# Layer 2 of a four-layer kernel in one stage: projections of the values for all heads at once, branch and adapter products inside the attention loop, output product in its tail

## The chip, the cores and the metric

The kernel runs on all eight NeuronCores of one Trainium2 chip. Four cores share one of two sequences of 512 tokens. Each of the four computes layers 0 to 2 for the whole sequence, and layer 3 for its own 128 tokens only; the cores exchange nothing. The metric is the time on the device in microseconds (us) of the slowest core. A core has the engines TensorE (PE), ScalarE (ACT), VectorE (DVE) and GpSimd (POOL); SyncE (SP) only starts transfers, and ACT starts some.

## What is computed

Every layer adds to x the product of an attention-like mixer and the silu of a branch, both on the layer-normed x. The change concerns layer 2 alone:

```
xn = layernorm(x)                                   # (2, 512, 512)
q, k, v = xn@Wq.T+bq, xn@Wk.T+bk, xn@Wv.T+bv        # 32 heads of 16
s = softmax(causal(q@k.T / 4)) @ v                  # per head
s = s @ Wo.T + bo
g = silu(xn@weight.T + bias + adapter(xn))          # adapter: rank 16, chosen by sequence
x = x + s * g
```

Layer 0 has the same attention with 32 query heads over one shared key and value head, and a mixture of eight dense experts as its branch. Layer 1 is a retention with a gate, layer 3 a small attention.

## The kernel before

All matrices are 128 partitions by 512 columns. A product in near-fp32 precision is made of three passes: each operand is split into a high part (written by ACT as fp32r) and a low part (the difference, on DVE or POOL), and `product` (L87) runs high x high, high x low and low x high for each of the four chunks of 128 rows: 12 matmuls, lines L92, L93, L94. `xnT_high` and `xnT_low` hold the turned, layer-normed x.

A `Stage` owns buffers and semaphores; when it ends, the semaphores are cleared and all engines meet at a barrier. Layer 2 is four stages in a row: `layernorm` "ln2", `attention` (L280), `adapted_gate` (L1545), and then `layernorm` "ln3" of layer 3.

`attention` works on 32 heads as 16 pairs in 4 groups of 8 heads. Per group it projects queries, keys (`turned_product`, 12 matmuls of 512 columns each) and values (`value_product`: four token tiles of 12 matmuls with 128 columns, 48 in all). Queries and keys are split by `high` (ACT, L676) and `low` (DVE, L750), stored to DRAM three times each by SP (`store_queries`, `store_keys`, L409 to L419) and read back pair by pair (`load_pair`, L432, L435) in the layout that packs the three passes into one matmul of 64 rows.

The order of work is written out by hand. A loop runs over turns n = -2 to 16. In turn n PE scores the columns of pair n (`cols`, L588, in three rounds r), scores the rows of pair n+2 for its maxima (`rows` L565, with the causal mask L571), and weighs the values of pairs before (`values`, L605). DVE takes the row maxima (L770) and transposes them (L778), SP moves them into the query buffer (`load_maxima`, L439), ACT takes exponentials (L685), POOL zeroes the masked corner (`select`, L504). PE's projections of group g stand in the turns n = 4g-6 (queries), 4g-4 (keys), 4g-1 (values), ahead of round 2, all through PSUM bank 7. SP takes its transfers in one queue in program order: `load_maxima`, `load_pair`, next weights, finished parts (`parts`), query or key stores, normalization loads, one chunk of the branch's weights (L2819, L2821).

When a group's heads are done, their numerators and denominators go through DRAM and are divided (`norm` on POOL). The last quarter of the heads is finished in the next stage by `LastHeads` (store L258, fetch L262, reciprocal L267).

`adapted_gate` splits the dense weights and `wo` (L1631 high, L1587 low), runs the dense product for four token tiles (48 matmuls), the adapter product (12), the first tile of the output product, the adapter's second factor with the bias as plain fp32 matmuls (L1622), and the other three output tiles. ACT makes tanh (L1635) and half (L1636) of the branch; DVE makes the silu (L1674); POOL multiplies the output bias by it (L1647) and adds it to x (L1649); DVE gates and adds (`gate_x`, L828 to L831).

Layer 0 (`mix_and_experts`, L863) is written otherwise: one stage, experts' products spread over the attention loop, output product after the last value product. Its lines for the same operations are L1189 (rows), L1212 (columns), L1227 (values), L1351 (parts), L1416, L1531 and L1533 (last heads), L1420 (tanh).

## Time and profile before

| | us |
|---|---|
| median of 3 runs | 1081.93 |
| lowest, highest | 1077.9, 1146.51 |
| profiled execution | 1075.08 |
| its span, slowest core | 1073.3 |
| spans of the eight cores | 1055.4 to 1073.3 |
| PE busy in the span | 896.4 (84%) |
| DVE, ACT, POOL busy | 601.2, 455.1, 430.8 |

The profile is of one execution, on the slowest core. Times in the rows count from the start of the span. "Releaser" is what ended an engine's idle time. Matmuls overlap, so the steps between starts tell the pace, not their durations. Layer 2 lies from about 774 us (its layernorm) to 1007 us.

### The profile page before, as it was taken

What the parts mean: (1) busy time and instruction counts of PE and PEld (TensorE: products, weight loads), DVE (VectorE), ACT (ScalarE), POOL (GpSimd) and SP (SyncE); (2) the same over time, 40 slices, a digit from 0 to 9 for tenths busy, and PEclk for the clock granted to TensorE, in tenths of its full rate; (3) what the DMA queues carried; (4) which work ended last, traced back from release to release, by engine and by line L of the source; (5) the groups of instructions that cost most, each with busy time, mean ns of one, the idle gap of its engine ahead of it and who ended that gap; (6) DMA issues with size and microseconds to landing.
All of it is one profiled execution on the core that took longest, in us unless ns stands there. A gap on an engine that the chain in (4) does not pass through costs nothing. (4 is left out here: it accounts for less than half of the span.)

```text
span 1073.3 us, 13952 instructions; the slowest of 8 cores (1055.4 to 1073.3 us)
## 1 busy us (share of the span) xinstructions
PE 896.4 (84%) x4768; PEld 667.3 (62%) x4768; DVE 601.2 (56%) x1102; ACT 455.1 (42%) x939; POOL 430.8 (40%) x434
## 2 busy tenths in 40 slices
PE   4999979976679999998999999969566679768687
PEld 3866646655557777776877676756455446536447
DVE  4565545354568494939495857752625344434733
ACT  3344434543354636454554546353322234253132
POOL 1244446632656564545565554540020221252310
PEclk8899989997899999999999999989767689788865
DMA  6545433303373323232324242400044564322010
GB/s 153 165 110 138 106 102 99 108 30 111 93 132 87 91 62 89 67 98 79 98 62 107 49 108 69 99 1 1 23 145 151 142 192 136 118 80 79 0 25 10
DMA packets 50118, 97.04 MB, mean 90 GB/s; under 512 B 7488, under 2 KB 8256, under 8 KB 49952
## 3 DMA queue, kind: packets, MB, share of 16 engines
q1 hardware_dynamic: 46592, 85.66, 28.2%
q10 hardware_dynamic: 3456, 10.49, 4.2%
q8 instruction: 39, 0.64, 0.2%
q14 instruction: 31, 0.25, 0.1%
HBM read 82.03 MB, written 17.10 MB: 92 GB/s over the span
## 5 line engine op out<-in xcount | busy, mean ns | idle before, releaser
L2333 POOL TENSOR_TENSOR ret_wl<-mix_pieces,ret_wh 128x512 fp32r<-128x512 f32 x116 | 150.4, 1319 | 83.4 <-ACT ret_wh L2226 83.4
L2407 DVE SCALAR_TENSOR_TENSOR ret_dec<-ret_rows,mix_lw,ret_limit 128x128 f32<-128x128 f32 x128 | 102.4, 859 | 10.9 <-DMA ret_rows<-decay_rows 10.5
L92 PE MATMUL banks<-xnT_high,ret_wh 128*128 128x512 f32 x196 | 87.3, 445 | 7.2 <-DVE ret_wl L1823 4.0
L2226 ACT ACTIVATE ret_wh<-mix_pieces 128x512 fp32r<-128x512 f32 x116 | 68.5, 623 | 46.2 <-PE banks L94 19.6
L94 PE MATMUL banks<-xnT_high,ret_wl 128*128 128x512 f32 x196 | 79.5, 405 | 0.0
L93 PE MATMUL banks<-xnT_low,ret_wh 128*128 128x512 f32 x196 | 79.4, 405 | 0.0
L92 PE MATMUL banks<-ret_wh,ret_yh 128*128 128x512 f32 x128 | 54.8, 428 | 24.3 <-DVE ret_yl L2442 24.3
L770 DVE TENSOR_REDUCE l_mcol<-banks 128x2 fp32r<-128x1024 f32 (+1 forms) x64 | 49.7, 810 | 45.0 <-PE banks L571 45.0
L685 ACT ACTIVATE l_probs<-banks 128x1024 f32<-128x1024 f32 (+1 forms) x48 | 41.4, 880 | 69.7 <-PE banks L588 69.7
L2347 POOL TENSOR_TENSOR ret_qT<-ret_rope_a,ret_rope_b 128x512 f32<-128x512 f32 x32 | 42.9, 1340 | 67.2 <-DVE ret_rope_b L2423 51.7
L1344 ACT ACTIVATE l_probs<-banks 128x1024 f32<-128x1024 f32 (+1 forms) x48 | 41.8, 878 | 62.2 <-PE banks L1212 62.2
L494 POOL TENSOR_TENSOR l_wl<-mix_w,l_wh 128x512 fp32r<-128x512 f32 x12 | 15.3, 1287 | 124.8 <-ACT l_wh L666 124.8
L1101 POOL TENSOR_TENSOR mixed<-mixed,l_acted 128x512 f32<-128x512 f32 x28 | 36.3, 1296 | 68.8 <-ACT l_acted L1332 68.8
L92 PE MATMUL banks<-ret_wh,xnT_high 128*128 128x512 f32 x144 | 62.7, 436 | 0.0
L1441 DVE TENSOR_REDUCE l_mcol<-banks 128x2 fp32r<-128x1024 f32 (+1 forms) x64 | 50.1, 812 | 19.2 <-PE banks L1195 18.7
L2242 ACT ACTIVATE ret_half_gate<-banks 128x512 f32<-128x512 f32 x36 | 21.5, 596 | 86.4 <-PE banks L94 74.1
L93 PE MATMUL banks<-ret_wl,xnT_high 128*128 128x512 f32 x144 | 57.5, 399 | 0.0
L94 PE MATMUL banks<-ret_wh,xnT_low 128*128 128x512 f32 x144 | 57.3, 398 | 0.0
L92 PE MATMUL banks<-mix_we_high,xnT_high 128*128 128x512 f32 x128 | 54.9, 429 | 0.0
L2508 DVE SCALAR_TENSOR_TENSOR ret_rn<-banks,ret_rinv,ret_silu 128x128 f32<-128x128 f32 x128 | 35.8, 340 | 33.5 <-ACT ret_rinv L2308 33.3
L94 PE MATMUL banks<-ret_wh,ret_yl 128*128 128x512 f32 x128 | 53.1, 415 | 0.0
L93 PE MATMUL banks<-ret_wl,ret_yh 128*128 128x512 f32 x128 | 52.9, 413 | 0.0
(363 smaller groups left out, 2374.7 us busy)
## 6 DMA issues: line engine op xcount, KB each, us to landing
mix_pieces<-in_l_gw SPq DMA_DIRECT2D x36, 256.0 KB
l_qp<-l_q SPq DMA_DIRECT2D x32, 256.0 KB, 4.1
mix_pieces<-in_l_q SPq DMA_DIRECT2D x32, 256.0 KB
mix_pieces<-in_l_wo SPq DMA_DIRECT2D x32, 256.0 KB
ret_rows<-decay_rows SPq DMA_DIRECT2D x32, 256.0 KB, 5.0
mix_we_raw<-in_l_we ACTq DMA_DIRECT2D x14, 512.0 KB, 5.8
l_q<-l_qh SPq DMA_DIRECT2D x16, 256.0 KB
l_kp<-l_k SPq DMA_DIRECT2D x16, 256.0 KB, 3.9
```

Of the source, the lines that this page charges most:

```text
L92: pe.matmul(out, lh, rh, start=(start and c == 0), stop=False)
L93: pe.matmul(out, lh, rl, start=False, stop=False)
L94: last = pe.matmul(out, ll, rh, start=False, stop=(stop and c == n - 1))
L685: act.activation(probs[:, m % PS, :, off:off + widths[r]], ps[:, b:b + 2, 0:widths[r]], ACT.Exp, scale=SCALE).then_inc(exp_done, 1)
L770: last = dve.reduce_max(mcol[:, m % 2, i:2 * NT:NT], ps[:, b:b + 2, off:off + size], AX.X)
L1101: pool.tensor_tensor(f[:, t, :], f[:, t, :], acted[:, i % 2, :], ALU.add).then_inc(summed, 1)
L1344: act.activation(probs[:, m % PS, :, off:off + widths[r]], ps[:, b:b + 2, 0:widths[r]], ACT.Exp, scale=SCALE).then_inc(exp_done, 1)
L1441: last = dve.reduce_max(mcol[:, m % 2, i:2 * NT:NT], ps[:, b:b + 2, off:off + size], AX.X)
L2226: act.activation(parts(p)[0], w[:, i % RING, :], ACT.Copy).then_inc(w_high, 1)
L2333: pool.tensor_tensor(low_part, w[:, i % RING, :], f32(high_part), ALU.subtract).then_inc(w_low, 1)
L2347: pool.tensor_tensor(out, ra[:, (c - 1) % 2, :], rb[:, (c - 1) % 2, :], ALU.add).then_inc(roped, 1)
L2407: last = dve.scalar_tensor_tensor(out=dec[:, s % 2, h, :], in0=rows[:, s % ROWS, h, :], scalar=lw[:, t, c:c + 1], in1=limit[:, :], op0=ALU ...
```

## The change

`attention`, `adapted_gate` and `LastHeads` go; one function, `mix_and_branch`, does both in one stage, inside an outer stage that holds the weights. What it computes is the same.

- The values of all 32 heads are projected at once: per token tile 12 matmuls with 512 columns. Three tiles come ahead of the loop, the fourth in it. `wv` comes as four chunks of 256 KB, loaded in the layernorm.
- `BranchWeights` passes 13 chunks (4 of `wv`, the adapter's, 4 dense, 4 of `wo`) through four raw buffers. ACT starts the later loads, from its own queue, and splits the high parts; POOL makes the low parts (DVE two of them, ahead of the loop).
- A product is placed by its sub-turn s = 3(n+2)+r: `PAIR_USES`. Queries and keys of group g go into the same turn, 4g-5. The adapter product stands in turn 1, the dense tiles in turns 2, 5, 9, 11, each with its bias matmul. ACT keeps half of each in `mixed`.
- SP stores queries and keys of a group in one go (`store_group`, turns 0, 4, 8). The pads are written in turns before.
- The output product follows the last value product, chunk by chunk; its last chunk waits for the last heads. Division by logarithm and exponential, as for the other groups, in place of the reciprocal. The gating's operations are those of before.
- The rows' choice matrix `sel` is loaded in turn 8, the layer-3 weights in "ln3".

```diff
-class LastHeads:
...
-def attention(core, name, first, oh, ol, last_heads, shared_kv, biased, load_ahead):
...
-def adapted_gate(core, name, oh, ol, last_heads, wo_in, w, w_in, load_ahead):
...
+class BranchWeights:
+    Z, DENSE, OUT, COUNT = 4, 5, 9, 13
...
+def mix_and_branch(core, name, first, bw, sel, sel_in):
...
+    PAIR_USES = {0: ("v", 3), 1: ("q", 1), 2: ("k", 1), 4: ("z", 0), 6: ("d", 0), 7: ("q", 2), 8: ("k", 2), 10: ("d", 1),
+                 13: ("q", 3), 14: ("k", 3), 17: ("d", 2), 20: ("d", 3)}
+    CHUNK_AT = {4: 5, 6: 6, 8: 7, 10: 8, 43: 9, 45: 10, 47: 11, 49: 12}
+    SPLIT_AT = {9: 2, 20: 3}
...
+        def use_at(s):
+            return PAIR_USES.get(s // 2) if s % 2 else None
+        def kept_at(s):
+            return PAIR_USES.get(s // 2 - 1) if s >= 2 and s % 2 == 0 else None
...
+        @block.sync
+            store_pads(0)
+            load_w(1)
+            store_group(0)
+            for m in range(PG):
+                load_pair(m)
+            for n in range(-LEAD, NP + 1):
+                if 0 <= n + LEAD - 1 < NP:
+                    load_maxima(n + LEAD - 1)
+                if PG <= n + LEAD + 1 < NP:
+                    load_pair(n + LEAD + 1)
...
+                if n in (0, 4, 8):
+                    store_group(n // 4 + 1)
...
+        @block.tensor
+            turned_product(0, 0)
+            turned_product(0, 1)
+            for t in range(3):
+                value_product(t)
+            pe.wait_ge(mask_made, 1)
+            last_use = ("q", 0)
+            for n in range(-LEAD, NP):
+                for r in range(3):
+                    if n >= 0:
+                        cols(n, r)
+                    if n + LEAD < NP:
...
+                        rows(n + LEAD, r)
+                    if r < 2:
+                        for quad, j in values_at(n)[r:r + 1]:
...
+                            values(quad, j)
+                    use = use_at(3 * (n + LEAD) + r)
+                    if use:
+                        pe.wait_ge(*emptied(last_use))
...
+            for quad, j in values_at(NP):
+                values(quad, j)
+            for c in range(KC):
+                pe.wait_ge(*low_of(bw.OUT + c))
...
+                    pe.wait_ge(o_low, c + 1)
...
+                for t in range(NT):
...
+                    last = product(pe, ps[:, OUT_BANKS[t], :], [(oh[:, c, t * P:(t + 1) * P], ol[:, c, t * P:(t + 1) * P])],
+                                   [(bw.high[:, c, :], bw.low[:, c, :])], start=(c == 0), stop=(c == KC - 1))
...
+        @block.scalar
+            split_high(0, 0)
+            split_high(0, 1)
+            for q in range(KC):
+                chunk(q)
+            high(0, 0)
+            high(1, 0)
+            for q in range(KC, 2 * KC):
+                load_chunk(q)
...
+            act.activation(oh[:, G - 1, :], num[:, :], ACT.Copy).then_inc(o_high, 1)
+            act.wait_ge(pv_done, NQ)
+            for t in range(NT):
+                act.activation(th[:, t // 2, t % 2, :], half[:, t, :], ACT.Tanh).then_inc(tanh_done, 1)
```

Three places as the order of instructions shows them, before and after. First PE's row scores, columns and products at the end of turn 0. `l_kp`, `l_qp` are the key and query buffers, `l_wh` the split projection weights. Before:

```order
L565 MATMUL banks<-l_kp,l_qp 128x384 x2
L565 MATMUL banks<-l_kp,l_qp 128x128 x2
L571 MATMUL banks<-l_maskr 128x256 x4
L92 MATMUL banks<-xnT_high,l_wh 128x512
L93 MATMUL banks<-xnT_low,l_wh 128x512
L94 MATMUL banks<-xnT_high,l_wl 128x512
```

The changed kernel, at the same place and into turn 1 (`heads_chunk_high` is the split adapter weight):

```order
L1316 MATMUL banks<-l_kp,l_qp 128x384 x2
L1316 MATMUL banks<-l_kp,l_qp 128x128 x2
L1322 MATMUL banks<-l_maskr 128x256 x4
L1339 MATMUL banks<-l_qp,l_kp 128x256 x2
L1316 MATMUL banks<-l_kp,l_qp 128x256 x2
L1322 MATMUL banks<-l_maskr 128x128 x4
L1339 MATMUL banks<-l_qp,l_kp 128x512 x2
L1316 MATMUL banks<-l_kp,l_qp 128x512 x2
L1322 MATMUL banks<-l_maskr 128x128 x4
L92 MATMUL banks<-xnT_high,heads_chunk_high 128x512
```

The key product of group 1 has left turn 0 for the turn before it; the adapter product stands after round 0 of turn 1.

Second SP's queue from the first maxima to the loads of pair 4. Before:

```order
L439 DMA l_qp<-l_mrow 2x4x128 [waits l0_parts_stored0] x2
L416 DMA l_k<-l_kh 8x16x512 [waits l0_biased_done]
L417 DMA l_k<-l_kh 8x16x512
L419 DMA l_k<-l_kl 8x16x512 [waits l0_acted_done]
L2819 DMA mix_w_dense<-in_l_w 128x512
L439 DMA l_qp<-l_mrow 2x4x128 [waits l0_parts_stored0]
L432 DMA l_qp<-l_q 128x512 [waits l0_kv_split,l0_parts_in]
L435 DMA l_kp<-l_k 128x512 [waits l0_out_done]
```

After (semaphores are reused, so their names are those of layer 0):

```order
L1161 DMA l_qp<-l_mrow 2x4x128 [waits l0_o_high]
L1136 DMA l_q<-l_qh 8x16x512 [waits l0_q_in0]
L1137 DMA l_q<-l_qh 8x16x512
L1139 DMA l_q<-l_ql 8x16x512 [waits l0_q_in1]
L1141 DMA l_k<-l_kh 8x16x512 [waits l0_max_in2]
L1142 DMA l_k<-l_kh 8x16x512
L1144 DMA l_k<-l_kl 8x16x512 [waits l0_max_in3]
L1161 DMA l_qp<-l_mrow 2x4x128 [waits l0_o_high]
L1155 DMA l_qp<-l_q 128x512 [waits l0_q_in3,l0_step]
L1157 DMA l_kp<-l_k 128x512 [waits l0_k_projected]
```

The query stores, which stood two turns earlier, now lie directly ahead of the key stores; the weight chunk is gone from this queue.

Third PE at the loop's end. Before, the value products of the last two pairs, the stage's end and the dense product:

```order
L605 MATMUL banks<-l_probs,l_vaug 32x384 x4
L605 MATMUL banks<-l_probs,l_vaug 32x256 x4
L66 UNCONDITIONAL_BRANCH
L1603 UNCONDITIONAL_BRANCH
L92 MATMUL banks<-gate_wh,xnT_high 128x512
L93 MATMUL banks<-gate_wl,xnT_high 128x512
```

After:

```order
L1356 MATMUL banks<-l_probs,l_vaug 32x384 x4
L1356 MATMUL banks<-l_probs,l_vaug 32x256 x4
L92 MATMUL banks<-heads_chunk_high,l_oh 128x512
L93 MATMUL banks<-heads_chunk_low,l_oh 128x512
L94 MATMUL banks<-heads_chunk_high,l_ol 128x512
```

The output product (`l_oh`, `l_ol`: the split attention result) takes the place of the boundary and the dense product.

## Rows read from the trace of the kernel before

**Rows 1.** Busy time by stretch: first row names the columns, (x) counts instructions

```profile
core 6: us, PE busy (x) PEld busy (x) DVE busy (x) ACT busy (x) POOL busy (x), PEclk, DMA share, GB/s
782.00:808.00 26.00, 14.43 (x74) 12.52 (x76) 3.97 (x7) 5.88 (x9) 7.67 (x6) 0.70 0.54 173
821.60:959.30 137.70, 106.01 (x840) 71.86 (x841) 59.40 (x120) 53.10 (x70) 37.22 (x76) 0.81 0.42 128
1033.00:1073.00 40.00, 33.34 (x116) 25.10 (x116) 12.51 (x29) 8.72 (x22) 2.54 (x2) 0.51 0.02 7
58.90:214.40 155.50, 137.54 (x948) 93.31 (x944) 81.60 (x155) 75.65 (x113) 79.06 (x107) 0.97 0.40 112
140.00:180.00 40.00, 33.65 (x236) 22.69 (x237) 19.86 (x38) 20.82 (x31) 21.81 (x29) 0.87 0.34 96
222.00:234.00 12.00, 11.77 (x51) 9.11 (x49) 4.74 (x7) 8.78 (x14) 3.19 (x3) 1.00 0.10 38
```

**Rows 2.** Groups by line, 821.6 to 959.3: busy, mean ns | idle before, releasers

```profile
L588 PE MATMUL banks<-l_qp,l_kp 64*128 64x512 f32 (+3 forms) x128 | 24.8, 431 | 17.0 <-DMA l_qp<-l_mrow 15.6 <-DVE l_mcol L770 1.3
...
L565 PE MATMUL banks<-l_kp,l_qp 64*128 64x512 f32 (+3 forms) x112 | 19.9, 392 | 13.6 <-issue 8.3 <-ACT l_probs L685 4.8 <-DMA l_kp<-l_k 0.5
```

**Rows 3.** Groups by line on PE, layer 0's loop, 58.9 to 214.4

```profile
L92 PE MATMUL banks<-mix_we_high,xnT_high 128*128 128x512 f32 x96 | 40.9, 426 | 0.0
...
L92 PE MATMUL banks<-xnT_high,l_wh 128*128 128x512 f32 x8 | 3.4, 423 | 0.0
```

**Rows 4.** PE in order of time: start, us, line, operation, [idle before <-releaser]

```profile
807.45 0.80 PE L565 MATMUL banks<-l_kp,l_qp 64*128 64x512 f32 x2 [7.75 <-DMA l_kp<-l_k]
...
821.64 0.79 PE L588 MATMUL banks<-l_qp,l_kp 64*128 64x512 f32 x2 [5.05 <-DMA l_qp<-l_mrow]
...
837.25 0.79 PE L588 MATMUL banks<-l_qp,l_kp 64*128 64x512 f32 x2 [3.81 <-DMA l_qp<-l_mrow]
...
840.74 0.79 PE L565 MATMUL banks<-l_kp,l_qp 64*128 64x512 f32 x2 [2.70 <-issue]
```

**Rows 5.** In order of time, second stage: first loads of two products, bias matmuls

```profile
982.17 0.19 PEld L92 LDWEIGHTS banks<-xnT_high,gate_wzh 128*128 128x128 f32 x1
...
984.97 0.19 PEld L92 LDWEIGHTS banks<-gate_wh,mix_oh 128*128 128x128 f32 x1
...
987.96 3.59 PE L1622 MATMUL banks<-gate_zw,gate_zT 128*128 128x512 f32 x8
```

**Rows 6.** The chain that ended last: start, us, what (512, then 128 columns)

```profile
1022.33 0.43 PE banks L93
...
1027.52 0.11 PE banks L92
```

**Rows 7.** In order of time: last copy, POOL's first, gate's last, next layernorm

```profile
963.27 0.60 ACT L738 ACTIVATE mix_parts<-banks 128x512 f32<-128x512 f32 x1 [2.57 <-PE banks L605]
...
990.97 1.28 POOL L1647 TENSOR_TENSOR gate_biased<-gate_th,gate_bo 128x512 f32<-128x512 f32 x1 [18.50 <-DVE gate_th L1674]
...
1006.05 0.69 DVE L831 BATCH_NORM_STATS2 stats<-x_sb 128x6 f32<-128x512 f32 x1
...
1007.71 0.38 DVE L178 BATCH_NORM_AGGREGATE ln_mean_var<-stats 128x2 f32<-128x6 f32 x4 [0.97 <-PEq L69]
```

**Rows 8.** In order of time, layer 0's tail: last copy, last low split, tanh

```profile
216.84 0.60 ACT L1351 ACTIVATE l_parts<-banks 128x512 f32<-128x512 f32 x1 [0.35 <-PE banks L1227]
...
227.82 0.69 DVE L1533 TENSOR_TENSOR l_ol<-l_o,l_oh 128x512 fp32r<-128x512 f32 x1 [0.70 <-ACT l_oh L1416]
...
229.10 0.63 ACT L1420 ACTIVATE l_probs<-mixed 128x512 f32<-128x512 f32 x1
```

**Rows 9.** In order of time: key split, last key store, load of pair 4's keys

```profile
828.41 0.69 ACT L676 ACTIVATE l_kh<-banks,l_qkb 128x512 fp32r<-128x512 f32 x1 [3.63 <-PE banks L94]
...
830.43 0.67 SPq L419 DMA_DIRECT2D l_k<-l_kl  x1
...
837.81 0.33 SPq L435 DMA_DIRECT2D l_kp<-l_k  x1
```

1136 lines of the change are left out of this document (505 added, 631 removed).

## Prediction, made before the changed kernel was run

> **What bounds the kernel now.** I read the busy time by stage first. The layer-2 stretch runs from 782.5 us to 1006.7 us. Its attention loop, from the first column scores at 821.6 to the last value products at 959.3, takes 137.7 us, in which PE is busy 106.0 us at a granted clock of 0.81 [rows 1]. The layer-0 loop does the same 16 turns of attention in 155.5 us, at 0.97, but holds 24 expert products and 2 query products besides [rows 1, 3]. So layer 2 loses time to waits and to a low clock, and not to work.
>
> Second, the groups by line: in the layer-2 loop PE stood idle 17.0 us before its column scores, 15.6 of it for the DMA that brings the row maxima, and 13.6 us before its row scores, 8.3 of it in pair loads that the view calls "issue" [rows 2]. Third, PE in order of time shows where. The loop starts at 807.45, when the first keys land; it stops 5.05 us at 821.64, 3.81 us at 837.25, 2.70 us at 840.74 [rows 4]. There are seven such stops in all, 15.6+8.3 = 23.9 us: one before turn 0, the others in pairs around turns 2, 6 and 10, where a new group of four pairs begins. After them the clock is at its lower level, 1.2 GHz, and a 512-column matmul steps every 0.43 us instead of 0.23 at 2.4 GHz [rows 5, 6].
>
> Fourth, the tail. The last value product ends where ACT copies it, 963.27. After that come a stage boundary, the weight splits, the dense product, the output product and the gating, to 1006.05+0.69 = 1006.74: 43.5 us [rows 7]. In layer 0 the output product and the gating lie in the attention's own stage [rows 8].
>
> **The change, part by part.**
>
> *Work on PE.* One product of twelve 512-column matmuls takes (984.97-982.17) = 2.80 us at the full clock, 12x0.43 = 5.1 us at the low one [rows 5, 6]. A value product of a group in the old form is 48 matmuls of 128 columns: 48x0.11 = 5.3 us at full clock [rows 6]. It becomes 12 of 512, 2.8 us; 10 us of PE work disappear over four. Into the loop come the adapter product (2.8) and four dense products with one fp32 bias matmul each. Four of those took 3.59 us, 0.9 each, so 3.7 per dense product [rows 5].
>
> *Prologue, up to the loop's start.* PE does three value products of 2.8 instead of one of 5.3, +3 us, in a wait for keys that is 7.75 us long [rows 4]: nothing. The four weight chunks in the layernorm lie under it. But ACT issues four more chunks (1 MB) right after the first keys are split, beside the key stores and the first pair loads. In this stretch DMA moves 173 GB/s at a share of 0.54 [rows 1]; 1 MB costs 1/0.173 = 6 us if it queues wholly in front, nothing if the free share takes it all. I take +2.5, nearer to the free share, since the last of that megabyte need not be ahead of the first pair; bounds 0 and 6. The Trainium skill (DMA: Bandwidth & Descriptors, Issuing engines are not separate DMA queues) has it that transfers started by different engines interleave on the same 16 DMA engines, so ACT's queue buys no separate lane; by it alone I would take the 6 us end. No row here separates the two.
>
> *Start of the loop to the first column scores.* Now 14.2 us, with a query product (4 us, between the two levels) and a wait of 5.05 for the first maxima [rows 4]. After: the fourth value product, the query and the key product of group 1, 5.1+2.8+2.8 = 10.7 us, in place of these 9. +1.5 us, and no less than 0 nor more than 4 if the clock is up or down throughout; the key product has left the loop for it.
>
> *The loop.* What one turn of attention costs with its ordinary waits I take from layer 0: (155.5 - 26x2.80)/16 = 5.17 us [rows 1, 3, 5]. Left in the loop are q2, k2, q3, k3 and the adapter (5x2.80 = 14.0) and four dense ones (14.7): 82.7+14.0+14.7 = 111.4. Before it was 137.7: -26.3. Bounds: from below PE's own busy time in layer 0, (137.5-72.8)/16 = 4.0 a turn, 93.4 us. From above before's own turn with all its stalls, (137.7 - 5x2.8 - 3x5.3)/16 = 6.7: 136.
>
> *Why the stalls should go.* Now SP's queue stands in a wait for the key split of turn 0, 4 or 8, and the maxima of the next turns are queued behind it. ACT splits the keys from 828.41, the last store is issued at 830.43, the keys are stored at 837.81 and the pair's rows start at 840.74: 12.3 us, with a turn and a half to hide them [rows 4, 9]. After, the key product lies at the end of turn -1, 3 or 7. The next group's rows come after one turn without a product (5.2) and one with (8.0 to 8.9), 13.2 to 14.1 us. What is late next: the six stores now leave in one burst of 1.5 MB, where three stores and a chunk (1 MB) took 7.4 us to land [rows 9]; in that proportion 11 us, hence 0.5 to 4 us of stall at each of three groups. But the query stores leave before the key split is done. I take 1 us each, +3.
>
> *Splits and halves.* The eight later chunks are split on ACT and POOL within the loop, 0.7 us each on ACT, as its key split [rows 9], and 1.3 on POOL, as its bias multiplication [rows 7]. POOL was busy 37.2 us of 137.7, ACT 53.1 [rows 1]: hidden. If ACT's cover failed (turn 0 holds two chunks, two DMA issues and a key split beside its exponentials) it would be some 1 us once.
>
> *Tail.* From the copy of the last value product: layer 0 needs 229.10-216.84 = 12.3 us to its first tanh, with the same DMA round trip, logarithm, exponential and split [rows 8]. Tanh 0.63 and a silu of 0.69 after it: POOL starts at +13.6. From POOL's first bias multiplication to the stage's end it is 1006.74-990.97 = 15.8 us [rows 7], the same operations after as before. 29.4 in place of 43.5: -14.0. The output product is 4x2.8 us; its last quarter waits for the last low split, 228.51-216.84 = +11.7, and ends at +14.5, under POOL. Bounds: if POOL did not matter, the four gatings on DVE, 4x3x0.69 from +12.4, would end at +20.7, -22.8; if the round trip through DRAM took 4 us more than in layer 0, -10. The value products before it run warm, 216.84-214.4 = 2.4 us instead of 963.27-959.3 = 4.0: -1.6 [rows 1, 7, 8]. One more stage exit: a whole one costs 1007.71-1006.74 = 0.97, part of it shared, +0.5, bounds 0 and 1 [rows 7]. The layer-3 weights (512 KB) are now issued in the layernorm, 12 us before their use: nothing; uncovered some 3 us at 173 GB/s.
>
> **Sum.** +2.5 +1.5 -26.3 +3 -14.0 -1.6 +0.5 = -34.4 us. The profiled execution took 1075.08 us (span 1073.3), hence 1040.7. The median of the runs shown is 1081.93, the lowest 1077.9; beside the middle of these three, about 1078, I say 1044.
>
> **Rivals.**
>
> *The stops stay (1060).* The burst lands late, PE stops at the three groups and falls to the low clock. For it: before's stores needed 7.4 us for 1 MB. Against: the slack above. With 4 us of stall and as much again for the low clock at each, 24 instead of 3, and a little back for half of it already in the 5.17: about +16, 1060.
>
> *Denser PE, lower clock (1058).* The layer-0 loop was granted 0.87 from 140 to 180 us [rows 1]. The new loop's work on PE is 64.7+28.7 = 93 us; if all of it ran so it would take 93x(1/0.87-1) = 14 us more: 1058. Against it: the two work the same way and layer 0 as a whole had 0.97, its tail 1.00. The Trainium skill (TensorE: Matmul & The Clock Gate, Seeing it yourself) speaks against this change: once three cores of a die run dense matmuls, a peak-current limiter holds the die at 13/16 of the clock. By that rule the loop costs 21 us more and the result is 1065; the 1.00 granted in layer 0's tail, on eight cores at once, does not show it [rows 1].
>
> *Low level throughout, slower than before (1107).* In the last stretch, 1033 to 1073, PE is busy 33.3 of 40 us and yet granted 0.51 [rows 1]: activity alone does not secure the full clock. If the new loop sat at 1.2 GHz, its 93 us of work would cost 93 us more, less some 30 of waits and gaps that they absorb: +63, 1107. It cancels the gain once about 0.55 of the loop's work is at the low level and makes the kernel slower by over 2% from 0.9. Against: that stretch consists of transposes and 8-column matmuls, the loop of the forms that had 0.97.
>
> *More than forecast (1024).* The turns come down towards PE's own 4.0 us, -18, or the tail towards DVE's bound, -9; either goes some way.
>
> **How the numbers follow.** Forecast (1030 to 1057) 0.67, stops stay 0.13, clock 0.87 or 13/16 0.07, low level 0.03, more than forecast 0.10. The predicted time is the first's, 1044. The range 1024 to 1065 leaves out about half of the last case and the 1107: 0.1, and the ends of the others. A measurement of this kernel can tell about 2% from no change, here 1060. Faster by over 2%: the forecast, the last case, and a little over a third of the two middle ones, 0.84; within 2% 0.13; slower 0.03.
>
> **What would show it.** Right: the waits before the column and row scores together fall from 30.6 us to about 15; the loop takes 105 to 118 us at a clock above 0.9; PE steps straight from value products to the output product; last copy to stage end 28 to 31 us. Wrong: a stop of over 3 us at turns 2, 6 or 10 with key loads as the releaser; a loop start over 5 us later after the layernorm; a tail in which the output product, and not POOL, ends last; a loop of over 125 us at an unchanged number of stalls.

## The result and the profile after

The changed kernel takes 1064.1 us (median of 4 runs, 1064.0 to 1067.9) against 1081.8 us for the kernel before on the same chip: a ratio of 0.986 with a 95% interval of 0.982 to 0.989. The forecast was 1044. The sign was right, the gain was about half of the forecast one: 17.7 us instead of some 34 to 38. The time lies just inside the range of 1024 to 1065, but a gain of 1.4% is one that the forecast had given 0.13 (within 2%), against 0.84 for more. On a second chip the same kernel gave 0.992 (0.988 to 0.997).

All following rows of the changed kernel are of its core 3, the slowest of the profiled execution (span 1066.1 us). First the busy time by stretch. The first row is the wait for the first keys and what follows, the second the loop (first column scores to last value products), the third the end of the kernel, the last layer 0's loop; they answer to [rows 1].

```profile
core 3: us, PE busy (x) PEld busy (x) DVE busy (x) ACT busy (x) POOL busy (x), PEclk, DMA share, GB/s
801.00:827.00 26.00, 19.11 (x77) 15.08 (x77) 8.38 (x10) 3.17 (x5) 7.33 (x6) 0.83 0.70 213
842.70:968.80 126.10, 98.81 (x749) 62.07 (x748) 60.76 (x123) 58.35 (x81) 43.47 (x81) 0.89 0.47 139
1033.00:1073.00 40.00, 26.62 (x107) 22.38 (x106) 8.54 (x19) 6.69 (x17) 2.52 (x2) 0.56 0.02 7
60.00:214.00 154.00, 136.34 (x943) 92.56 (x943) 80.50 (x154) 75.66 (x111) 77.20 (x105) 0.97 0.40 112
```

The loop takes 126.1 us at a clock of 0.89, where 111 and three stalls of 1 us had been forecast. Next the groups by line in that stretch, as in [rows 2]: busy, mean ns | idle before, and what ended it.

```profile
L1356 PE MATMUL banks<-l_probs,l_vaug 128*32 128x512 f32 (+3 forms) x224 | 25.5, 533 | 8.7 <-POOL l_probs L1232 4.8 <-ACT l_parts L1463 3.9
L1339 PE MATMUL banks<-l_qp,l_kp 64*128 64x512 f32 (+3 forms) x128 | 24.3, 421 | 3.9 <-DVE l_mcol L1554 2.0 <-DMA l_qp<-l_mrow 1.8
L1316 PE MATMUL banks<-l_kp,l_qp 64*128 64x512 f32 (+3 forms) x112 | 18.9, 373 | 10.4 <-issue 8.3 <-ACT l_probs L1456 2.1
L92 PE MATMUL banks<-xnT_high,l_wh 128*128 128x512 f32 x16 | 6.7, 422 | 2.0 <-DVE l_ql L1535 2.0
```

The wait for the maxima's transfer is down from 15.6 us to 1.8. Waits before column and row scores together are 3.9+10.4 = 14.3 us, where the prediction named about 15 as the sign that all was well. But the 8.3 us put down to "issue", the late pair loads, are as large as before to the tenth, and two more groups now carry idle time: the value products 8.7 us, and 2.27 us more ahead of the last of them (with that wait it is 11.1 against 5.7 before by the mean of eight cores, POOL 7.2 against 4.0 of it), and the key product 2.0. PE in order of time shows the places (start, us, line, operation, [idle before <-releaser]), the counterpart of [rows 4]:

```profile
822.95 0.79 PE L1316 MATMUL banks<-l_kp,l_qp 64*128 64x512 f32 x2 [6.89 <-DMA l_kp<-l_k]
...
832.39 0.50 PE L92 MATMUL banks<-xnT_high,l_wh 128*128 128x512 f32 x1 [1.94 <-DVE l_vaug L1541]
...
838.22 0.67 PE L92 MATMUL banks<-xnT_high,l_wh 128*128 128x512 f32 x1 [1.76 <-DVE l_ql L1535]
...
854.24 0.50 PE L1339 MATMUL banks<-l_qp,l_kp 64*128 64x512 f32 x2 [1.18 <-DMA l_qp<-l_mrow]
857.08 0.79 PE L1316 MATMUL banks<-l_kp,l_qp 64*128 64x512 f32 x2 [2.35 <-issue]
...
891.91 0.49 PE L1339 MATMUL banks<-l_qp,l_kp 64*128 64x512 f32 x2 [0.46 <-DMA l_qp<-l_mrow]
895.66 0.50 PE L1316 MATMUL banks<-l_kp,l_qp 64*128 64x512 f32 x2 [3.26 <-issue]
...
960.04 1.93 PE L1356 MATMUL banks<-l_probs,l_vaug 128*32 128x512 f32 x8 [4.85 <-POOL l_probs L1232]
...
968.82 3.66 PE L1356 MATMUL banks<-l_probs,l_vaug 128*32 128x512 f32 x32 [2.27 <-POOL l_probs L1232]
```

Stops stand at turns 2 and 6 (and 10, with 0.19 and 2.74 us), and one of 4.85 us in turn 14, for POOL's selection. Behind it eight value matmuls take 1.93 us; in turn 4, at full clock, they take 1.06. The clock is then at its 1.2 GHz level. POOL's own rows show what stood ahead of that selection, which ends at 959.99: a chunk split, the three operations of a normalization, the selection of the turn before, and two more chunk splits.

```profile
950.13 1.27 POOL L1130 TENSOR_TENSOR heads_chunk_low<-heads_chunk_raw,heads_chunk_high 128x512 fp32r<-128x512 f32 x1 [7.45 <-ACT heads_chunk_high L1430]
951.37 1.28 POOL L1238 TENSOR_TENSOR l_numerators<-l_numerators,l_inverse 128x512 f32<-128x512 f32 x1
...
954.63 1.48 POOL L1232 TENSOR_SCALAR_AFFINE_SELECT l_probs<-l_probs 128x256 f32<-128x256 f32 x4
956.08 2.48 POOL L1130 TENSOR_TENSOR heads_chunk_low<-heads_chunk_raw,heads_chunk_high 128x512 fp32r<-128x512 f32 x2
958.51 1.48 POOL L1232 TENSOR_SCALAR_AFFINE_SELECT l_probs<-l_probs 128x256 f32<-128x256 f32 x4
```

The tail, in order of time, against [rows 7]: ACT's last copy, POOL's first bias multiplication, the last statistics, the next layernorm.

```profile
972.56 0.60 ACT L1463 ACTIVATE l_parts<-banks 128x512 f32<-128x512 f32 x1 [3.67 <-PE banks L1356]
...
986.19 1.58 POOL L1267 TENSOR_TENSOR l_probs<-l_probs,l_bo 128x512 f32<-128x512 f32 x1 [13.92 <-DVE l_probs L1612]
...
1000.14 0.69 DVE L258 BATCH_NORM_STATS2 stats<-x_sb 128x6 f32<-128x512 f32 x1
...
1002.41 0.38 DVE L178 BATCH_NORM_AGGREGATE ln_mean_var<-stats 128x2 f32<-128x6 f32 x4 [1.58 <-PEq L69]
```

From copy to end it is 1000.83-972.56 = 28.3 us, in place of 43.5.

The eight cores of one execution differ by up to 16 us in span, which hides what an edit of a few us does. So the table gives the mean over the eight cores of each profiled execution, read between the same instructions everywhere: from the square root of layer 2's layernorm to the first row scores (keys), from there to the first column scores (start), the loop with its busy and idle PE time and granted clock, from the last parts copy to the square root of the next layernorm (tail), and from root to root (layer 2). The ratio is that of whole times to the kernel before, with its interval; "-" where too few undisturbed runs remained. r1_stores to r4_cover ran on one chip, a0_after to r8_scrap on a second, r9_fill to r12_final on a third.

| kernel | keys | start | loop | busy | idle | clock | tail | layer 2 | ratio |
|---|---|---|---|---|---|---|---|---|---|
| before | 30.7 | 14.7 | 135.2 | 103.7 | 31.5 | 0.84 | 46.1 | 230.4 | 1 |
| changed | 33.8 | 18.8 | 126.7 | 99.0 | 27.7 | 0.89 | 31.4 | 214.6 | 0.986 (0.982-0.989) |
| r1_stores | 34.3 | 19.0 | 120.8 | 97.0 | 23.8 | 0.91 | 31.5 | 209.5 | 0.981 (0.976-0.986) |
| r2_cut | 34.2 | 18.4 | 124.6 | 91.0 | 33.6 | 0.84 | 30.8 | 211.7 | 0.982 (0.978-0.986) |
| r3_late | 33.8 | 18.9 | 124.6 | 97.4 | 27.2 | 0.91 | 31.2 | 212.8 | 0.986 (0.980-0.992) |
| r4_cover | 33.8 | 14.6 | 127.1 | 101.6 | 25.5 | 0.90 | 31.0 | 209.9 | 0.982 (0.977-0.987) |
| a0_after | 33.9 | 18.8 | 125.9 | 97.8 | 28.1 | 0.91 | 31.1 | 213.8 | 0.992 (0.988-0.997) |
| r6_best | 34.1 | 15.1 | 118.5 | 98.8 | 19.8 | 0.92 | 30.9 | 201.8 | 0.979 (0.971-0.986) |
| r7_hold | 30.6 | 14.9 | 118.7 | 98.8 | 19.9 | 0.93 | 31.9 | 199.4 | - |
| r8_scrap | 33.7 | 19.3 | 136.4 | 100.4 | 36.1 | 0.87 | 31.1 | 224.5 | 1.001 (0.996-1.006) |
| r9_fill | 34.2 | 18.5 | 126.3 | 102.5 | 23.8 | 0.92 | 30.7 | 213.6 | 0.978 (0.971-0.986) |
| r10_cutbest | 34.4 | 14.1 | 117.9 | 94.2 | 23.7 | 0.86 | 30.7 | 200.7 | 0.975 (0.968-0.983) |
| r11_partspool | 34.0 | 18.7 | 120.9 | 99.3 | 21.5 | 0.88 | 31.8 | 208.5 | - |
| r12_final | 30.8 | 14.9 | 125.4 | 101.1 | 24.2 | 0.89 | 31.1 | 205.6 | 0.981 (0.975-0.988) |

The ratios carry the chip and the rest of the kernel with them. a0_after is the changed kernel itself, and layer 0, which no edit touches, took 242 us in it by the mean against 236 in the first profile. That mean hides two groups: cores 4 to 7 took 235 to 239 us, cores 0 to 3 took 248 to 250, and for most of layer 0's loop these four were granted 0.81 of the clock (a0_after, core 0):

```profile
60.00:140.00 80.00, 75.19 (x481) 52.58 (x479) 45.76 (x85) 36.46 (x53) 34.28 (x49) 0.81 0.35 105
```

Four cores of r6_best, r7_hold and r11_partspool and two of r8_scrap and r9_fill had the same in their layer 0. In no kept profile was it so in layer 2's loop, where the clock has only its two levels; so the columns of layer 2 can be compared over chips where totals can't. For edits worth under 10 us I go by the stage. The loop of one kernel varies by 5 to 8 us from core to core (123.1 to 129.9 for the changed one); the mean of eight is good to 1 or 2 us (126.7 and 125.9 for the changed kernel on two chips).

### The profile page after: what moved, and what is told of

Its sections match the earlier page's. It is cut to its first block and busy times, and to the rows that moved or that the text cites. A ratio compares the mean times of both kernels' runs of the same rounds, so it can differ in the third digit from the quotient of the medians.

```text
span 1066.1 us, 13672 instructions; the slowest of 8 cores (1050.2 to 1066.1 us)
## 1 busy us (share of the span) xinstructions
PE 895.5 (84%) x4624; PEld 664.8 (62%) x4624; DVE 594.6 (56%) x1097; ACT 458.2 (43%) x941; POOL 434.1 (41%) x437
## 5 line engine op out<-in xcount | busy, mean ns | idle before, releaser
L92 PE MATMUL banks<-xnT_high,ret_wh 128*128 128x512 f32 x196 | 90.1, 460 | 5.0 <-DVE ret_wl L1758 4.0
L92 PE MATMUL banks<-ret_wh,ret_yh 128*128 128x512 f32 x128 | 54.9, 429 | 21.6 <-DVE ret_yl L2377 21.5
L868 DVE TENSOR_REDUCE l_mcol<-banks 128x2 fp32r<-128x1024 f32 (+1 forms) x64 | 50.1, 813 | 19.0 <-PE banks L622 18.4
L2177 ACT ACTIVATE ret_half_gate<-banks 128x512 f32<-128x512 f32 x36 | 21.5, 597 | 86.0 <-PE banks L94 73.7
L2443 DVE SCALAR_TENSOR_TENSOR ret_rn<-banks,ret_rinv,ret_silu 128x128 f32<-128x128 f32 x128 | 35.9, 342 | 39.4 <-ACT ret_rinv L2243 39.2
L2225 ACT ACTIVATE ret_yh<-banks,ret_gw 128x512 fp32r<-128x512 f32 x31 | 21.2, 685 | 75.0 <-PE banks L2103 75.0
```

The source lines that it names most:

```text
L92: pe.matmul(out, lh, rh, start=(start and c == 0), stop=False)
L868: last = dve.reduce_max(mcol[:, m % 2, i:2 * NT:NT], ps[:, b:b + 2, off:off + size], AX.X)
```

## The experiments

**The order of the stores.** SP issued the six stores of group 2 late (SP's rows of the changed kernel; the query split had been done by 874.94):

```profile
880.07 0.32 SPq L1199 DMA_DIRECT2D l_head_parts<-l_parts  x1
880.43 0.65 SPq L1136 DMA_DIRECT2D l_q<-l_qh  x1
...
882.48 1.37 SPq L1141 DMA_DIRECT2D l_k<-l_kh  x1
...
885.44 1.74 SPq L1144 DMA_DIRECT2D l_k<-l_kl  x1
...
892.82 0.32 SPq L1157 DMA_DIRECT2D l_kp<-l_k  x1
```

The query stores stood behind SP's wait for the head parts, the key stores behind them, and the load of the keys at 892.82 ends 2.8 us later in the stop of 3.26 us.

```diff
                 if n == 1 - LEAD:
                     store_pads(1)
+                    store_queries(1)
...
+                if n in (4, 8):
+                    store_queries(n // 4 + 1)
+                if n in (0, 4, 8):
+                    store_keys(n // 4 + 1)
                 if parts_at(n) is not None:
...
-                if n in (0, 4, 8):
-                    store_group(n // 4 + 1)
```

> The changed kernel with SP's stores in another order: the three query stores of group 1 leave in turn -1, those of groups 2 and 3 and then the key stores leave ahead of the store of the head parts, instead of behind it. Nothing else differs. In the changed kernel's profile PE stops 2.35, 3.26 and 2.74 us before the rows of turns 2, 6 and 10, and SP issued the six stores of group 2 only from 880.43 us on, behind a wait for the parts copy, though the query split was done at 874.94. Theory A (the stores leave late and in one burst, and the stops follow from it): key stores of group 2 issue 1.8 us earlier and with half the burst gone; the stops of turns 6 and 10 fall to under 1 us, turn 2 by 1 to 2 us, with some low-clock time behind each; total 1057 to 1060 against 1064.1 for the changed kernel. Theory B (the round trip of store, semaphore and load takes its time however early the queries leave): the stops shrink by no more than the 1.8 us of the earlier key stores, total 1061 to 1064. Theory C (the stops cover other waits, so the loss moves to the maxima or the value products): stops gone, total 1063 to 1065.

The loop went from 126.7 to 120.8 us; idle time fell by 3.9 and busy time by 2.0 (clock 0.89 to 0.91). The same rows of SP now (core 3):

```profile
874.78 0.65 SPq L1136 DMA_DIRECT2D l_q<-l_qh  x1
...
877.40 0.57 SPq L1143 DMA_DIRECT2D l_k<-l_kh  x1
...
888.34 0.32 SPq L1159 DMA_DIRECT2D l_kp<-l_k  x1
```

From the first key store to the key load it is 10.9 us (10.3 in the changed kernel): the round trip is no shorter, it only begins sooner after the key product, and the stop of turn 6 is 1.82 us. The 5.9 us in the loop have theory A's size. But the stops for the keys behave as theory B says: they shrank by 1.4 us at turn 6 and 0.9 at turn 10 (1.82 and 1.89 are left), not under 1 us as theory A had it, and turn 2 has 2.71. The rest of the idle time that went lay before the column scores, where the waits for the maxima (1.8 us by the mean) are gone. The order was a cause, worth 6 us, and not the only one. The total, 1062.5, lies in theory B's range and is not separable from 1064.

**More bytes in the burst.**

```diff
+                if g >= 1:
+                    for i in range(3):
+                        sp.dma_start(scrap_d[g, i], f32(ql[:, :])).then_inc(scrapped, 16)
                 sp.wait_ge(k_high, g + 1)
```

> The changed kernel with three more stores of 256 KB into unused memory in each of the three groups, between the query and the key stores: the burst is 2.25 MB instead of 1.5. Work is added, none left out. Theory A (the burst's bytes set when the keys can be loaded): at the 173 GB/s of the prologue 0.75 MB cost 4.3 us, the stops of turns 2, 6 and 10 grow by 3 to 4 us each, with low clock behind them the total is 1076 to 1086. Theory B (latency, not bytes: the DMA engines are busy only half of the time and take the stores beside the others): stops grow by under 1.5 us, total 1064 to 1070.

The loop grew by 9.7 us (10.5 against a0_after on the same chip), 3.2 to 3.5 us for each 0.75 MB, as theory A had it in sum, and the total is 7 us above a0_after on the same chip. But the time lies at another place than expected (r8_scrap, core 2, PE in order of time):

```profile
850.47 0.80 PE L1344 MATMUL banks<-l_qp,l_kp 64*128 64x512 f32 x2 [4.91 <-DMA l_qp<-l_mrow]
853.79 0.79 PE L1321 MATMUL banks<-l_kp,l_qp 64*128 64x512 f32 x2 [2.52 <-issue]
...
895.31 0.80 PE L1344 MATMUL banks<-l_qp,l_kp 64*128 64x512 f32 x2 [5.52 <-DMA l_qp<-l_mrow]
897.85 0.79 PE L1321 MATMUL banks<-l_kp,l_qp 64*128 64x512 f32 x2 [1.74 <-issue]
```

The maxima, 4 KB issued just behind the burst, keep PE waiting for 5 us, and the keys then for only 2.5 and 1.7 us more. The burst of stores held up what SP issued next, although that was small. Bytes and number of stores grew together here, so they are not separated: SP itself took longer over each store when they came close together (core 2, second burst; the maxima are the last row).

```profile
881.23 4.82 SPq L1143 DMA_DIRECT2D l_scrap<-l_ql  x3
...
888.90 1.64 SPq L1165 DMA_DIRECT2D l_qp<-l_mrow  x1
```

In the changed kernel the same place shows only 1.18, 0.46 and 0.19 us: the maxima were within a microsecond or two of being the stop.

**The same work in other places.**

```diff
-    PAIR_USES = {0: ("v", 3), 1: ("q", 1), 2: ("k", 1), 4: ("z", 0), 6: ("d", 0), 7: ("q", 2), 8: ("k", 2), 10: ("d", 1),
-                 13: ("q", 3), 14: ("k", 3), 17: ("d", 2), 20: ("d", 3)}
+    PAIR_USES = {1: ("q", 1), 2: ("k", 1), 3: ("v", 3), 4: ("z", 0), 7: ("q", 2), 8: ("k", 2), 9: ("d", 0), 10: ("d", 1),
+                 13: ("q", 3), 14: ("k", 3), 16: ("d", 2), 17: ("d", 3)}
-    CHUNK_AT = {4: 5, 6: 6, 8: 7, 10: 8, 43: 9, 45: 10, 47: 11, 49: 12}
+    CHUNK_AT = {8: 5, 10: 6, 12: 7, 14: 8, 43: 9, 45: 10, 47: 11, 49: 12}
```

> The changed kernel with the same products in other free rounds: the fourth value product after the query and key product of group 1 instead of ahead of them, and the first and the last dense product moved behind the key products of groups 2 and 3, so that each group's round trip through DRAM has 2.8 to 3.7 us more of PE work beside it (the four dense chunks are split four slots later to allow it). Same instructions, other places. Theory A (the stops are the time by which the key loads come too late, and work in between covers it): stops of 2.35, 3.26 and 2.74 us fall to under 0.5, start of loop (first rows to first columns) 18.8 down to about 15, low-clock stretches behind the stops shorter; total 1052 to 1057. Theory B (turns with two products run the exponentials dry and the freed turns no faster): loop shorter by at most 3, total 1061 to 1064.

The start fell by 4.2 us and the loop rose by 0.4 with 2.8 us more work in it. The group of the row scores shows what became of the key stops (core 6, its slowest): no "issue" is left.

```profile
L1316 PE MATMUL banks<-l_kp,l_qp 64*128 64x512 f32 (+3 forms) x112 | 18.4, 363 | 6.3 <-ACT l_probs L1456 3.6 <-DMA l_kp<-l_k 2.7
```

The stops shrank, if not to the under 0.5 us each of theory A, and the layer gained 4.7 us and not the 7 to 12 expected; the head parts now cost 5.2 us instead of 3.9, and the clock hardly rose.

**Waits on ACT and POOL.** Two attempts at the 4.85 us of turn 14. The first:

```diff
-    CHUNK_AT = {4: 5, 6: 6, 8: 7, 10: 8, 43: 9, 45: 10, 47: 11, 49: 12}
+    CHUNK_AT = {4: 5, 6: 6, 8: 7, 10: 8, 43: 9, 48: 10, 51: 11, 53: 12}
...
-                    if r == 1 and norm_at(n) is not None:
-                        norm(norm_at(n))
                     if r == 2 and n >= 0:
                         select(n)
+                    if r == 2 and norm_at(n) is not None:
+                        norm(norm_at(n))
```

> The changed kernel with POOL's order at the end of the loop altered: the selection of a turn goes ahead of the normalization of that turn, and the splits of output-weight chunks 10, 11 and 12 come at later slots (48, 51, 53 instead of 45, 47, 49). In the changed kernel's profile PE waits 4.85 us at 960.04 for POOL's selection, behind three chunk splits of 1.3 us and a normalization of 3.2 us; nothing like it stood in the kernel before. Theory A (POOL's queue is a cause of its own, worth those 4.85 us and the low clock of 1 to 2 us behind it): idle time before the value products falls from 8.7 us to about 4, total 1058 to 1060. Theory B (the late chunk splits then hold up the output product, or the last selection is late anyway): loop shorter by 4, tail longer by 2 to 4, total 1062 to 1065.

```profile
935.00 1.07 PE L1356 MATMUL banks<-l_probs,l_vaug 128*32 128x512 f32 x8 [2.49 <-POOL l_probs L1232]
...
944.25 3.73 PE L1356 MATMUL banks<-l_probs,l_vaug 128*32 128x512 f32 x32 [4.75 <-POOL l_probs L1232]
```

What turn 14 won (4.85 to 2.49) the last value products lost (2.27 to 4.75; r3_late, core 2): the postponed chunk splits now lay ahead of the last selection. By the mean of eight cores POOL's waits before the value products are 6.5 us in place of 7.2. The loop's 2 us are within its scatter. Theory B was right that the gain is given back, if not on the place; and the kernel before had had waits of this kind too, smaller by the mean. The second attempt kept the selections free of both, and took ACT's copy of the head parts from behind the exponential:

```diff
-    CHUNK_AT = {4: 5, 6: 6, 8: 7, 10: 8, 43: 9, 45: 10, 47: 11, 49: 12}
+    CHUNK_AT = {4: 5, 6: 6, 8: 7, 10: 8, 43: 9, 48: 10}
...
+                    if r == 0 and parts_at(n) is not None:
+                        keep_parts(parts_at(n))
                     if n >= 0:
                         exponentials(n, r)
-                    if r == 0 and parts_at(n) is not None:
-                        keep_parts(parts_at(n))
...
+                    if r == 2 and n >= 1 and norm_at(n - 1) is not None:
+                        norm(norm_at(n - 1))
             norm(norm_at(NP))
+            low_chunk(pool, 11)
+            low_chunk(pool, 12)
```

> The changed kernel with two of the four edits of r6_best alone: ACT copies the head parts ahead of the first exponential of the turn, and POOL's normalization moves a turn later with the last two output-weight splits behind the loop. Stores and products stay in the changed kernel's order. Theory A (each wait has its own cause, and the parts of r6_best add up: r1_stores gave 5.9 us in the loop, r4_cover 2.4): waits for the head parts 3.9 to 0 and for the selection 5.8 to 3, loop from 126.7 to 119 to 122 us. Theory B (what is removed in the turns returns at the next stop for the keys, since the round trip through DRAM starts and ends at fixed events): loop 123 to 126 us, waits before the row scores up by what the value products lost.

The loop fell to 120.9 us. The group of the value products lost its wait for the head parts entirely (core 5, the slowest), and POOL's part of it fell from 7.2 to 3.4 us by the mean, while the key stops stayed and grew a little:

```profile
L1358 PE MATMUL banks<-l_probs,l_vaug 128*32 128x512 f32 (+3 forms) x228 | 26.3, 538 | 3.4 <-POOL l_probs L1232 3.4
...
L1318 PE MATMUL banks<-l_kp,l_qp 64*128 64x512 f32 (+3 forms) x112 | 19.2, 378 | 13.1 <-issue 9.4 <-ACT l_probs L1458 3.7
```

Theory A: 5.8 us from two orders on ACT and POOL. Only POOL's is a cost that the prediction lacked. Layer 0's loop, from which its turn price comes, has waits for the head parts too, and more of them (changed kernel, core 3, 60 to 214 us; the kernel before has the same 5.6 and 1.6):

```profile
L654 PE MATMUL banks<-l_probs,l_vaug 128*32 128x512 f32 (+3 forms) x224 | 21.8, 461 | 7.2 <-ACT l_parts L778 5.6 <-POOL l_probs L537 1.6
```

**All four together.** r6_best joins the edits of r1_stores, r4_cover and r11_partspool.

> The changed kernel itself, unaltered, on the chip that runs the three others of this call. First measured 1064.1 us, 0.986 of before. Both theories: 1062 to 1066, ratio 0.982 to 0.989; its loop 123 to 130 us on the eight cores, with 27 to 28 us of idle PE time.

> Four edits on the changed kernel together: the stores' order of r1_stores, the places of the products of r4_cover, ACT's copy of the head parts ahead of the first exponential of its turn instead of behind it (PE waits 1.29 us for it six times a loop, 3.9 us in all beside what other waits hide), and POOL's normalization moved a turn later, behind the selections, with the last two output-weight splits behind the loop. The work is the same. Theory A (a turn costs the 5.17 us of the prediction and the products their PE time; the excess over the predicted loop is stops of a named cause, and the low clock behind them): idle PE time in the loop falls from 27.7 to about 18 us, the clock rises to 0.95, the loop from 126.7 to 114 to 117 us though it has taken in the fourth value product (2.8 us), the start from 18.8 to 14.6; total 1046 to 1051. Theory B (removing one wait only uncovers the next, as the cut of 10.5 us of work that gave 2 us in the loop suggests; the clock stays near 0.9): loop 122 to 125 us, total 1055 to 1060.

a0_after came out at 1076.5 us and 0.992, outside what had been expected, with the loop where it was. The 12.4 us above the first 1064.1 are about what its four cores at 0.81 lost in layer 0 in the profiled execution (12 us). r6_best's loop takes 118.5 us with the fourth value product in it, so 115.7 for the old content; the forecast was 114.4. Of the 12.3 us that the loop had been too long, 11.0 were in these four orders (one by one they gave 5.9, 2.4 and 5.8, 14.1 in all, so some of it overlaps). That counts the value product at its full 2.8 us. Without pricing it, start and loop together: 130.1 us were forecast (15.7 and 114.4), the changed kernel took 145.5, r6_best takes 133.6. Theory A came nearest on the loop, 1.5 us above its band; the clock stayed at 0.92 where it had 0.95. (ACT's copy kept PE waiting for 1.29 us three times in the loop's rows, not six times as the expectation says; its sum of 3.9 is right.) Layer 2 is 12.8 us shorter, and on the same chip the median is 1062.2 us against 1076.5 for a0_after. The total forecast of 1046 to 1051 missed; r6_best too had four cores at 0.81 in layer 0.

**The megabyte in the prologue.**

```diff
-            for q in range(KC, 2 * KC):
-                load_chunk(q)
...
-            chunk(bw.Z)
...
+                    if s == 5:
+                        for q in range(KC, 2 * KC):
+                            load_chunk(q)
+                    if s == 7:
+                        chunk(bw.Z)
```

> r6_best with the four loads of adapter and dense chunks (1 MB), which ACT issues in the prologue beside the key stores and first pair loads, held back until turn -1, behind the query split of group 1; the adapter chunk's split moves behind them. Theory A (the megabyte delays the first pair): layernorm to first row scores falls from 33.8 to about 31 us, as before the change (30.7), total 2 to 3 us below r6_best, unless the held loads collide with the stores of group 1 and give it back at turn 2. Theory B (the 3 us come from the three value products' weight chunks or the splits ahead of the keys): 33 to 34 us, no gain.

(POOL's half of the adapter chunk's split moves with ACT's.) The stretch to the first rows fell from 34.1 to 30.6 us, and the loop stayed (118.7). The four loads cost 3.5 us of their 6: theory A, but for its total. It is the shortest layer 2 of all, 199.4 us, 31 less than before; its median of 1062.9 us over four runs can't rank it against r6_best.

**Less work on PE.** The two cuts test whether a product in the loop costs its PE time.

```diff
-                                                  for c in range(KC)], xrows(core, 0, T)).then_inc(z_projected, 1)
+                                                  for c in range(1)], xrows(core, 0, T)).then_inc(z_projected, 1)
...
-                product(pe, ps[:, FREE_BANK, :], xrows(core, t * P, P),
-                        [(bw.high[:, c, :], bw.low[:, c, :]) for c in range(KC)], stop=False)
+                product(pe, ps[:, FREE_BANK, :], xrows(core, t * P, P)[:1],
+                        [(bw.high[:, c, :], bw.low[:, c, :]) for c in range(1)], stop=False)
```

> The changed kernel with the adapter product and the four dense products in the loop cut to one of their four row blocks: 3 matmuls of 12 stay in each, the bias matmuls too. Left out is 5 x 9 x 0.234 = 10.5 us of PE work; the result is another. Theory A (PE's work plus waits that do not overlap with it set the loop, as the prediction's sum had it): the loop shrinks by about 10 us, to some 116, total 1054. Theory B (the products lie largely in time in which PE would wait for exponentials, maxima or pair loads anyway): the loop shrinks by under 5 us, total 1059 to 1063, and idle time before the row and column scores grows by what is missing.

> r6_best with the cut of r2_cut: adapter product and dense products with 3 matmuls of 12, 10.5 us of PE work left out of the loop; the result is another. In the changed kernel this cut gave 2 us in the loop. Theory A (products are the cover of the round trips; without them the waits for maxima and pair loads return even with the stores in the better order): loop 112 to 116 us against 118.5, waits for the maxima above 3 us, clock below that of r6_best (0.922). Theory B (without the old stops the products cost their PE time, so the marginal price is 2.1 of 2.1 us): loop 107 to 110 us, idle PE time unchanged at about 20 us.

10.5 us of work taken out gave 2.1 us of loop in the changed kernel and 0.6 in r6_best. The table says where they went. In r2_cut busy time fell by 8.0, so 2.5 us came back with the lower clock (0.89 to 0.84), and idle time rose by 5.9: on its slowest core the stops of turns 2, 6 and 10 became 6.9, 5.0 and 6.2 us, half of each for the maxima. In r10_cutbest busy time fell by only 4.6, so 5.9 us came back with the lower clock (0.92 to 0.86), and idle time rose by 3.9. r10_cutbest, core 3:

```profile
875.92 0.49 PE L1347 MATMUL banks<-l_qp,l_kp 64*128 64x512 f32 x2 [1.10 <-DMA l_qp<-l_mrow]
...
880.32 0.80 PE L1324 MATMUL banks<-l_kp,l_qp 64*128 64x512 f32 x2 [3.90 <-issue]
```

A stop of 3.90 us is back where r6_best's core 5 had 0.91 us. r6_best ran on another chip than r10_cutbest, so the 0.6 us is known to 1 or 2 us only. Theory B holds for r2_cut; in r10_cutbest both missed: A's mechanism was there (maxima 2.5 us, clock down), but still less time was saved than it gave. The products cover the round trips and keep the clock up; in these two loops they cost little.

**A filler in the stop.**

```diff
+                    if r == 0 and n in (2, 6):
+                        pe.wait_ge(*emptied(last_use))
+                        product(pe, ps[:, FREE_BANK, :], xrows(core, 0, P), xrows(core, 0, T))
```

> The changed kernel with two extra products of three matmuls of 512 columns, one between column and row scores of turn 2 and one at the same place of turn 6, where PE stops for the key load (2.35 and 3.26 us on core 3). They write a bank that holds nothing; 6 matmuls, 1.4 us at 2.4 GHz, of added work, none left out. Theory A (each stop costs its own length and, behind it, a stretch at 1.2 GHz that comes from PE's standing still): part of the stop is filled, the granted clock behind turns 2 and 6 rises, and the loop is shorter than the 126 to 127 us of the changed kernel by 1 to 4 us in spite of the added work. Theory B (the low stretches come whatever PE does in the stop, or a product of under a microsecond is too little): loop 126 to 128 us, low stretches at the same places.

The filler was larger than the expectation said: xrows holds four blocks, so it was 12 matmuls each time, 5.6 us in all and not 1.4. It closed the stops of turns 2 and 6, and the loop stayed at 126.3 us: idle time fell by 3.9, and busy time rose by 3.5 only, 2.1 less than the added work, with the clock up from 0.89 to 0.92. So 5.6 us of work went in at no cost that shows, a third of it paid by the clock (on another chip than the changed kernel, which leaves 1 or 2 us open). The loop did not get shorter as theory A had it, and what a low stretch alone costs is not separated, since the filler also waits for its bank (2.28 us in turn 2).

**One step too far.** r12_final is r7_hold with the query products of groups 2 and 3 and their stores a turn earlier.

```diff
-    PAIR_USES = {1: ("q", 1), 2: ("k", 1), 3: ("v", 3), 4: ("z", 0), 7: ("q", 2), 8: ("k", 2), 9: ("d", 0), 10: ("d", 1),
-                 13: ("q", 3), 14: ("k", 3), 16: ("d", 2), 17: ("d", 3)}
+    PAIR_USES = {1: ("q", 1), 2: ("k", 1), 3: ("v", 3), 4: ("z", 0), 6: ("q", 2), 8: ("k", 2), 9: ("d", 0), 10: ("d", 1),
+                 12: ("q", 3), 14: ("k", 3), 16: ("d", 2), 17: ("d", 3)}
...
-                if n in (4, 8):
-                    store_queries(n // 4 + 1)
+                if n in (3, 7):
+                    store_queries(n // 4 + 2)
```

> r7_hold (the four edits of r6_best and the held chunk loads) with the query products of groups 2 and 3 one slot earlier, four rounds ahead of the key product instead of two, and their stores a turn earlier. In r6_best PE waits 1.0 us twice in the loop because the key product wants the bank that the query product has just filled. Theory A: these 2.0 us go, loop 116 to 117 us, layernorm to first rows 31 us, layer 2 in 197 to 199 us of each core against 214 for the changed kernel and 230 before; ratio to before 0.970 to 0.978. Theory B (the earlier product runs the exponentials of its turn dry or the held loads cost at turn 2): loop 119 us, ratio 0.978 to 0.984.

The 2.0 us for the query split went, and the loop became 6.7 us longer. Core 4 (the slowest), PE, then ACT and SP around the place:

```profile
908.48 0.58 PE L1325 MATMUL banks<-l_kp,l_qp 64*128 64x256 f32 x2 [7.52 <-ACT l_probs L1465]
```

```profile
906.23 0.63 ACT L1480 ACTIVATE l_inverse<-l_denominators 128x512 f32<-128x512 f32 x1 [6.70 <-DMA l_numerators<-l_head_parts]
```

```profile
893.37 0.66 SPq L1136 DMA_DIRECT2D l_q<-l_qh  x1
...
896.44 1.39 SPq L1215 DMA_DIRECT2D l_numerators<-l_head_parts  x1
```

The numerators' fetch, 256 KB, now follows three query stores on SP; ACT's logarithm waits 6.70 us for it, until 9.8 us after its issue, and the exponentials behind it on ACT keep PE for 7.52. By the mean of eight cores PE's waits for exponentials before the row scores rose from 5.7 to 11.6 us, which is most of the loss. Two things came together and are not separated here. The stores stand ahead of the fetch, as in the burst; and turn 7, which lost the query product, is shorter (7.4 us, against 10.9 on core 4 of r7_hold), so that the fetch is issued 1 us ahead of turn 8 and no longer 5.5.

## Why the prediction came out as it did

- **Prologue (+2.5):** +3.1 us by the table; near enough. r7_hold shows that the megabyte is its cause and costs 3.5 of the 6 us that full queueing would have cost. The rule of the Trainium skill that I weighed (DMA: Bandwidth & Descriptors, Issuing engines are not separate DMA queues) agrees in that ACT's loads did delay SP's; the measured price lies between my two ends.
- **Start of the loop (+1.5):** +4.1, just outside its bounds of 0 to 4. The three products took 4.4, 3.0 and 4.5 us, about the 10.7 forecast and a microsecond more for the low clock; the step left out that they share one bank, so that PE waits for DVE between them, 1.94 and 1.76 us in the rows above.
- **The loop (-26.3, and +3 for stops):** -8.5 by the means. This is the step that failed, in three parts. First, its base: the 137.7 us came from the longest of eight loops, whose mean is 135.2. Second, "I take 1 us each, +3": the stops were 10.2 us on core 3 (3.53, 3.72, 2.93), with the low clock behind them. Its reason, "the query stores leave before the key split is done", held in turn 0 alone, where they are issued 4.6 us ahead of the first key store (840.28 and 844.92 on core 3), and the stop of 3.53 us came all the same. In turns 4 and 8 they stood on SP behind a wait for the head parts (r1_stores), and a longer burst makes a longer wait (r8_scrap). Third, the price of a turn taken from layer 0 had no room for a wait that layer 2's own order makes: POOL's chunk splits and normalization ahead of the selection (4.85 us in turn 14; 7.2 us of such waits by the mean, against 1.6 in layer 0's loop), which "hidden" had priced at nothing. ACT's copy behind the exponential (1.29 us three times) is no part of the miss: the turn price from layer 0 holds 5.6 us of it.
- **5.17 us a turn** was a fair price for an undisturbed turn, though the nine below are chosen after the fact. On core 3 turns 0, 1, 4, 5, 7, 8, 9, 12 and 13, less 2.80 or 3.9 for each product in them, took 43.7 us, 4.85 each. The seven others (2, 3, 6, 10, 11, 14, 15) took 52.8, 7.5 each. Nine turns at 5.17 and seven with the +3 in them are 46.5 and 39.2: that is where the 11 us are. r6_best, which only reorders, came within 1.3 us of the forecast loop with its value product taken off, and within 3.5 us for start and loop together. That it comes so close is in part luck: it no longer waits for the head parts, a wait that the price of 5.17 contains.
- **The price of products** in the same term, 28.7 us of PE time added in full, was wrong as a marginal price: 10.5 us less of it gave 2.1 and 0.6. The sum came near only because turns and products were priced from a loop as full as this one should be.
- **Value products warm (-1.6):** 0. They ran at a granted clock of 0.64 (969.0 to 972.5 on core 3), right behind the stop of 2.27 us; in the kernel before it was 0.60.
- **Tail (-14.0) and stage exit (+0.5):** -14.7 for both by the table, in place of -13.5; right, with POOL starting 13.6 us after the copy as worked out. The output product ends at 988.8, under POOL, as forecast. The exit by itself is 1.58 us instead of 0.97, +0.6.
- **The rivals:** nearest is "the stops stay (1060)", whose time was 4 us from the measured one and whose chance was put at 0.13; the slack that spoke against it had been counted from the key product's place in the program, without SP's queue. That its time comes so near is in part luck: its stops of 4 us measured 3.4 each, and it has none of the waits on POOL. The level of 13/16 did come, but not where it was looked for. In the measured execution layer 0's loop kept 0.97 and layer 2's loop had 0.89 with its low stretches behind stops, while cores 2 and 3 were granted 0.81 for 121 us on end in layer 1. Neither that nor the low level held layer 2's loop.
- **What would show it:** "the waits before the column and row scores fall to about 15" was met at 14.3 and yet the loop was 12 us too long. Two of the signs of being wrong were met as well: a stop of over 3 us for the keys (3.26 at turn 6) and a loop of over 125 us (126.1) with stops still at turns 2, 6 and 10. The sign that was met had looked at two of the four groups in which idle time stands, and its 23.9 us of stops held one of 5.05 that lies ahead of the loop and not in it.

## What to carry to other kernels

Cost a stop by the queue, not by the arithmetic: list for each in-order engine (SP too) what stands ahead of the store, the copy or the selection that others wait for, and put small, urgent transfers ahead of bursts. A turn price borrowed from another loop holds only while nothing stops; keep a bound for each in-order engine that got new work in the turn, even where its busy time is far from full. PE work laid into round trips was nearly free in this loop, and taking it out gave little back, so the gain had to be looked for in orders and not in matmuls.
